# Frequency layer: inverse transform as even and odd half rows, residual and maximum in one instruction, activations scaled by 2048

## The edit

The inverse matmuls of a pair, 12 of 256 columns, become 12 of 128: the even part of a row goes to one half of the PSUM row and the odd part to the other (the tables have 128 columns instead of 256, and the edge terms follow). The matmul that adds the edge terms comes first. ACT copies the odd halves from PSUM to SBUF; DVE then makes the left half row as even + odd and the right one, in reversed order, as even - odd. One `tensor_tensor_reduce` adds x and takes the maximum, where a `scalar_tensor_tensor` and a `tensor_reduce` did. ACT's normalisation moves behind its two conversions. x1 and x2 now hold x times 2048 (XSCALE x WSCALE, WSCALE being 32 now), so that the frequency layer needs no scaling of the sum beyond the one constant of the instruction; in layers 0 and 1 the add multiplies x and takes PSUM as its second operand.

```diff
@@ -30,7 +30,8 @@
 FIN = 8
 LEVELS = 127.0
 AHEAD = 8
-XSCALE, WSCALE, RSCALE = 64.0, 16.0, 16.0
+XSCALE, WSCALE, RSCALE = 64.0, 32.0, 16.0
+UNIT = XSCALE * WSCALE
 
 DSCALE, ZSCALE = 16.0, 8.0
 MSCALE, YSCALE = 64.0, 0.5
@@ -79,11 +80,13 @@
     re[0] = 1 / W
     im = -2 * np.sin(th * np.outer(k[1:], half)) / W
     im[127] = -((-1.0) ** w) / W
-    inverse = np.stack([re, im], 1).reshape(128, 512)
+    inverse = np.stack([re, im], 1)[:, :, 0:128].reshape(128, 256)
     t["idft"] = CSCALE * inverse
     split["idft16"] = ISCALE * inverse
     wave = th * np.outer(k[1:128], w)
-    t["bias_rows"] = CSCALE * np.stack([(1 + (-1.0) ** w + 2 * np.cos(wave).sum(0)) / W, -2 * np.sin(wave).sum(0) / W])
+    rows = CSCALE * np.stack([(1 + (-1.0) ** w + 2 * np.cos(wave).sum(0)) / W, -2 * np.sin(wave).sum(0) / W])
+    near, far = rows[:, 0:128], rows[:, :127:-1]
+    t["bias_rows"] = np.concatenate([(near + far) / 2, (near - far) / 2], 1)
 
     h = np.arange(H)
     phi = np.stack([np.ones(H), np.cos(th * h), np.sin(th * h), h == 0])
@@ -97,7 +100,7 @@
     for d in range(3):
         cd, sd = np.cos(th * (d - 1)), np.sin(th * (d - 1))
         turn = np.array([[1, 0, 0], [0, cd, sd], [0, -sd, cd]])
-        rot[f2 < 3, :, d] = turn[:, f2[f2 < 3]].T / (XSCALE * RSCALE)
+        rot[f2 < 3, :, d] = turn[:, f2[f2 < 3]].T * UNIT / (XSCALE * RSCALE)
     t["turns"] = rot.reshape(128, 9)
     own = np.zeros((128, 48))
     own[p[f2 < 3], (p % 64)[f2 < 3]] = 1.0 / (XSCALE * RSCALE)
@@ -757,9 +760,9 @@
                 for j in range(2):
                     out = ys[:, slot, 2 * j:2 * j + 2, :]
                     dve.wait_ge(conv_done, at * 2 + j + 1 + FREE)
-                    nc.vector.scalar_tensor_tensor(out=out, in0=ps[(2 * k + j) % BANKS][:],
-                                                   scalar=1.0 / (XSCALE * WSCALE),
-                                                   in1=xs[:, x_slot(e, q), 2 * j:2 * j + 2, :],
+                    nc.vector.scalar_tensor_tensor(out=out, in0=xs[:, x_slot(e, q), 2 * j:2 * j + 2, :],
+                                                   scalar=1.0 if circular else UNIT,
+                                                   in1=ps[(2 * k + j) % BANKS][:],
                                                    op0=ALU.mult, op1=ALU.add).then_inc(evac, 1)
                 for j in range(2):
                     dve.wait_ge(evac, at * 2 + j + 1 + OUT)
@@ -1024,8 +1027,9 @@
         xt = sb("xt", [128, 2, 2, 2, 2, 128], F16)
         z = sb("z", [128, 2, 2, 2, 2, COLS], F16)
         yt = sb("yt", [128, 2, 2, 2, 2, 128], F16)
-        dft16, idft16 = sb("dft16", [128, 2, 2, NK], F16), sb("idft16", [128, 2, 2, W], F16)
-        dft, idft = sb("dft", [128, 2, W]), sb("idft", [128, 2, W])
+        dft16, idft16 = sb("dft16", [128, 2, 2, NK], F16), sb("idft16", [128, 2, 2, 128], F16)
+        dft, idft = sb("dft", [128, 2, W]), sb("idft", [128, 2, 128])
+        both, odd_part = sb("both", [128, 2, W]), sb("odd_part", [128, 2, 2, 128])
         brow, low_rows = sb("brow", [2, W]), sb("low_rows", [128, 1])
         ut, u48, zu, du = sb("ut", [128, 96]), sb("u48", [48, W]), sb("zu", [128, COLS]), sb("du", [128, W])
         cpq, cpq_high, first = sb("cpq", [128, 2 * W], F16), sb("cpq_high", [128, W], F16), sb("first", [128, W], F16)
@@ -1048,7 +1052,7 @@
         y_high, y_low = sem("y_high"), sem("y_low")
         i_done = sem("i_done")
         i_evac = sem("i_evac")
-        measured = sem("measured")
+        measured, unfolded, odd_done = sem("measured"), sem("unfolded"), sem("odd_done")
         per_sample = sem("per_sample")
 
         edge_product, edge_copy = sem("edge_product"), sem("edge_copy")
@@ -1134,14 +1138,13 @@
                     pe.wait_ge(bias_done, 1)
                 for b in range(2):
                     to = ps_i[:, k % 2, 256 * b:256 * b + 256]
+                    nc.tensor.matmul(to, adds[:, 2 * k + b, :], cpq[:, e * W:e * W + W], start=True, stop=False)
+                    if k == 0 and b == 0:
+                        nc.tensor.matmul(to, first_row[:], first[:], start=False, stop=False)
                     for i in range(2):
                         for n, (d, w) in enumerate(PASSES):
-                            nc.tensor.matmul(to, yt[:, k % 2, d, b, i, :], idft16[:, w, i, :],
-                                             start=i == 0 and n == 0, stop=False)
-                    if k == 0 and b == 0:
-                        nc.tensor.matmul(to, first_row[:], first[:], start=False, stop=False)
-                    last = nc.tensor.matmul(to, adds[:, 2 * k + b, :], cpq[:, e * W:e * W + W],
-                                            start=False, stop=True)
+                            last = nc.tensor.matmul(to[:, 128 * i:128 * i + 128], yt[:, k % 2, d, b, i, :],
+                                                    idft16[:, w, i, :], start=False, stop=i == 1 and n == 2)
                 last.then_inc(i_done, 1)
 
             def edges(t, part):
@@ -1164,8 +1167,8 @@
                 else:
                     pe.wait_ge(edge_copy, 5 * t + 4)
                     for i in range(2):
-                        last = nc.tensor.matmul(ps_c[:, 0:W], du[:, 128 * i:128 * i + 128], idft[:, i, :],
-                                                start=i == 0, stop=i == 1)
+                        last = nc.tensor.matmul(ps_c[:, 128 * i:128 * i + 128], du[:, 128 * i:128 * i + 128],
+                                                idft[:, i, :], start=True, stop=True)
                     last.then_inc(edge_product, 1)
 
             def step(u, k, first, last):
@@ -1210,6 +1213,12 @@
                 act.wait_ge(i_done, t * PAIRS + k + 1)
                 nc.scalar.activation(yt[:, k % 2, 0].rearrange("p b i m -> p (b i m)"), ps_m[:, k % 2], ACT.Copy,
                                      scale=YSCALE / (ZSCALE * MSCALE)).then_inc(y_high, 1)
+
+            def odd_halves(t, k):
+                act.wait_ge(i_done, t * PAIRS + k + 1 + 2)
+                act.wait_ge(unfolded, (t * PAIRS + k + 1) * 2)
+                nc.scalar.activation(odd_part[:, k % 2], ps_i[:, k % 2].rearrange("p (b f w) -> p b f w", b=2, f=2)[:, :, 1],
+                                     ACT.Copy).then_inc(odd_done, 1)
 
             def store(t, k):
                 if k % 2:
@@ -1252,14 +1261,15 @@
             def step(u, k, first, last):
                 edge_part(u, k, first, last, 0)
                 stage(each(high), u, k, 0, first, N)
+                stage(each(spectra), u, k, 2, first, N)
+                edge_part(u, k, first, last, 1)
+                stage(each(mixed), u, k, 3, first, N)
+                edge_part(u, k, first, last, 2)
                 if k + 2 < N:
                     each(normalise)(u, k + 2)
                 elif not last:
                     each(normalise)(u + 1, k + 2 - N)
-                stage(each(spectra), u, k, 2, first, N)
-                edge_part(u, k, first, last, 1)
-                stage(each(mixed), u, k, 3, first, N)
-                edge_part(u, k, first, last, 2)
+                stage(each(odd_halves), u, k, 4, first, N)
                 stage(each(store), u, k, 5, first, N)
 
             normalise(0, 0)
@@ -1303,6 +1313,7 @@
             dve.sem_inc(i_evac, FREE)
             dve.sem_inc(z_low, 1)
             dve.sem_inc(y_low, 2)
+            dve.sem_inc(unfolded, 4)
             nc.vector.memset(z[:], 0.0).then_inc(cleared, 1)
             nc.vector.memset(zu[:], 0.0).then_inc(cleared, 1)
             dve.wait_ge(cleared, 2)
@@ -1339,16 +1350,18 @@
 
                 slot, j = k // 2 % SLOTS, k % 2
                 out = ys[:, slot, 2 * j:2 * j + 2]
-                dve.wait_ge(i_done, t * PAIRS + k + 1 + 2)
+                dve.wait_ge(odd_done, t * PAIRS + k + 1)
+                even, odd = ps_i[:, k % 2].rearrange("p (b f w) -> p b f w", b=2, f=2)[:, :, 0], odd_part[:, k % 2]
+                nc.vector.tensor_tensor(both[:, :, 0:128], even, odd, ALU.add).then_inc(unfolded, 1)
+                nc.vector.tensor_tensor(both[:, :, 255:127:-1], even, odd, ALU.subtract).then_inc(unfolded, 1)
                 if j == 0:
                     dve.wait_ge(stored[slot], (t * 2 + k // 2 // SLOTS + 1) * 32)
-                nc.vector.scalar_tensor_tensor(out=out, in0=ps_i[:, k % 2].rearrange("p (b w) -> p b w", b=2),
-                                               scalar=1.0 / (YSCALE * ISCALE),
-                                               in1=xs[:, k % XS], op0=ALU.mult, op1=ALU.add
-                                               ).then_inc(i_evac, 1)
+                hold(dve, unfolded, (t * PAIRS + k + 1) * 2 + 4, gate)
+                nc.vector.tensor_tensor_reduce(out=out, in0=both[:], in1=xs[:, k % XS], scale=1.0 / UNIT,
+                                               scalar=-3.0e38, op0=ALU.add, op1=ALU.max,
+                                               accum_out=peaks[:, 0, k:k + 1]).then_inc(i_evac, 1)
```

(5 more changed lines are left out.)

## The program it belongs to

```python
def _L2_conv_ref(x, w_real, w_imag, b_real, b_imag):
    X = jnp.fft.rfftn(x, axes=(-2, -1), norm='backward')
    Xr, Xi = (jnp.real(X), jnp.imag(X))
    wr = jnp.transpose(jnp.flip(w_real, axis=(-2, -1)), (1, 0, 2, 3))
    wi = jnp.transpose(jnp.flip(w_imag, axis=(-2, -1)), (1, 0, 2, 3))
    Yr = _rconv(Xr, wr) - _rconv(Xi, wi) + b_real[:, None, None]
    Yi = _rconv(Xr, wi) + _rconv(Xi, wr) + b_imag[:, None, None]
    Y = lax.complex(Yr, Yi)
    return jnp.fft.irfftn(Y, axes=(-2, -1), norm='backward')
...
x = x + _L0_conv_ref(_gn(x), L0_conv_weight, ...)
x = x + _L1_conv_ref(_gn(x), L1_conv_weight)
x = x + _L2_conv_ref(_gn(x), L2_conv_w_real, L2_conv_w_imag, L2_conv_b_real, L2_conv_b_imag)
x = x + _L3_conv_ref(_gn(x), L3_conv_weight_int8, ...)   # quantises by max(abs(its input))
```

## Where the time went without the edit

| | before |
|---|---|
| median of 3 runs | 6748.41 us |
| profiled execution | 6749.51 us |
| its span | 6747.7 us |
| granted TensorE clock, mean | 0.969 |
| PE busy | 6135.5 us (91%) |
| DVE busy | 5123.9 us (76%) |
| ACT busy | 3628.9 us (54%) |
| POOL busy | 1528.0 us (23%) |
| frequency layer, span of about | 3450 to 5850 us |

### Its profile

The page is one execution under the profiler, slowest core; times in us unless marked ns, Lnnn a source line. Parts: engine busy times, 40 slices in busy tenths (PEclk is TensorE's granted clock), DMA queues, the critical chain, the costliest instruction groups (busy, mean ns, idle before and its releaser), DMA issues. The chain is left out here.

```text
span 6747.7 us, 181498 instructions
## 1 busy us (share of the span) xinstructions
PE 6135.5 (91%) x63602; PEld 3846.9 (57%) x63602; DVE 5123.9 (76%) x8004; ACT 3628.9 (54%) x5338; POOL 1528.0 (23%) x1692
## 2 busy tenths in 40 slices
PE   5999999996999999999089999999999999969998
PEld 2444444442444444444078888888888888833333
DVE  5999899995666666655768777787878788878888
ACT  5666666643444444443145555555555555558888
POOL 2000000001000000000345555455555555500000
PEclk9999999998999999999589999999999999989999
DMA  5666666654666666664067777787777787879999
GB/s 176 222 215 219 222 217 214 221 187 156 204 201 198 202 203 198 200 201 164 2 153 167 160 160 161 159 166 156 168 158 163 159 169 164 170 251 369 371 371 347
DMA packets 1011933, 1342.99 MB, mean 199 GB/s; under 512 B 652781, under 2 KB 658159, under 8 KB 1010927
## 3 DMA queue, kind: packets, MB, share of 16 engines
q1 hardware_dynamic: 861806, 897.60, 49.7%
q10 hardware_dynamic: 149504, 437.14, 20.0%
HBM read 543.31 MB, written 536.87 MB: 160 GB/s over the span
## 5 line engine op out<-in xcount | busy, mean ns | idle before, releaser
L516 PE MATMUL c_ps<-c_xp,c_wt 128*128 128x512 f16 (+1 forms) x9216 | 2182.1, 382 | 143.6 <-DMA c_hp<-c_xp 74.0
L516 PEld LDWEIGHTS c_ps<-c_xp,c_wt 128*128 128x128 f16 x9216 | 894.1, 98 | 1241.3 <-issue 184.0
L1124 PE MATMUL fl_pm<-mix,fl_z 128*128 128x128 f16 (+1 forms) x24576 | 1150.0, 207 | 2.0 <-issue 2.0
L1124 PEld LDWEIGHTS fl_pm<-mix,fl_z 128*128 128x128 f16 x24576 | 1094.8, 99 | 59.2 <-issue 15.9
L760 DVE SCALAR_TENSOR_TENSOR c_ys<-c_ps,c_xs 128x512 f32<-128x512 f32 x1024 | 684.2, 686 | 536.0 <-PE c_ps L524 535.1
L524 PE MATMUL c_ps<-c_hp,c_wt 96*128 96x512 f16 (+1 forms) x3072 | 843.3, 383 | 0.0
L1139 PE MATMUL fl_pi<-fl_idft,fl_yt 128*128 128x256 f16 x6144 | 813.5, 273 | 0.0
L1289 POOL TENSOR_TENSOR fl_xp<-fl_sd,fl_xp 128x512 f16<-128x512 f32 x512 | 594.7, 1162 | 912.9 <-ACT fl_xp L1199 912.0
L1283 POOL TENSOR_TENSOR fl_sd<-fl_xn 128x256 f32<-128x256 f32 x1024 | 724.6, 729 | 302.6 <-ACT fl_xn L1243 232.1
L742 DVE TENSOR_TENSOR c_xp<-c_xf,c_xp 128x1024 f16<-128x1024 f32 x512 | 624.7, 1220 | 181.8 <-ACT c_xp L606 131.9
L766 DVE BATCH_NORM_STATS2 c_stats<-c_ys 128x6 f32<-128x512 f32 x1024 | 653.4, 680 | 0.0
(11 more groups left out here) (169 smaller groups left out, 7395.1 us busy)
## 6 DMA issues: line engine op xcount, KB each, us to landing
x<-c_ys ACTq DMA_DIRECT2D x512, 512.0 KB, 3.9
c_xs<-in_x SPq DMA_DIRECT2D x256, 512.0 KB, 4.2
c_xs<-x SPq DMA_DIRECT2D x256, 512.0 KB, 4.1
fl_xs<-x SPq DMA_DIRECT2D x1024, 128.0 KB, 3.0
x<-fl_ys ACTq DMA_DIRECT2D x512, 256.0 KB, 3.9
qc_xs<-x SPq DMA_DIRECT2D x256, 512.0 KB, 5.5
out<-qc_ys SPq DMA_DIRECT2D x256, 512.0 KB, 4.6
c_hp<-c_xp SPq DMA_DIRECT2D x1024, 32.5 KB, 2.4
```

Of the source, the lines that this page charges most:

```text
L516: nc.tensor.matmul(ps[i % BANKS][:, :, to], wt[:, we, w, :], xp[:, d, slot, 2 * j:2 * j + 2, frm], start=s == 1 and n == 0, stop=False)
L1124: last = nc.tensor.matmul(bank[:, i0:i1, h, :], z[:, k % 2, d, b, h, shift:shift + 128], mix[:, w, g, 64 * c0:64 * c1], start=shift == 1 a ...
```

## Timing with the edit

Slower: a run takes 4.2% more time than it did.

The changed kernel takes 7030.24 us, the median of 4 runs (7011.3 to 7050.32), against 6748.52 us before: a ratio of 1.0416 with a 95% interval of 1.0382 to 1.045, slower by 282 us. 6630 us and a gain of 120 us had been forecast.

What follows compares the result with a forecast made beforehand. PE bounds the frequency layer before, DVE after: 4.2 us of DVE plus 0.5 of stalls make 4.7 a pair instead of 4.97. Over 512 pairs that is 140 us, cut to 120: 6630 us, between 6530 and 6770.

Steps and rivals of the forecast that it cites:

- PE was the bound of the frequency layer: Frequency layer before the change: PE busy 954 of 1000 us, DVE 790; a pair takes 4.97 us.
- twelve matmuls of half width: PE's inverse matmuls in a step: save 12 x 0.054 = 0.65 us, so 4.48 becomes 3.83.
- The two unfolding instructions: DVE, two new instructions of 256 elements: between half of 0.69 and 0.47, put at 0.42 us each.
- the other layers keep their times: Layers outside the frequency layer: no change in time; the change acts in about 2400 of 6748 us.
- the price of the instruction with the maximum: DVE in the frequency layer: taken at 0.69 us, that of the add it replaces.
- way to the other side: Frequency layer: add with maximum 1.2 us, ACT wait 0.2 a step; pair 5.3, kernel about 6900 us; slower overall 0.17.
- 4.2 us of VectorE and 0.5 us of stalls: A frequency-layer pair: DVE's 3.93 - 0.67 + 0.84 + 0.1 = 4.2 us, plus 0.5 on top, giving 4.7.
- wait on itself: DVE in a frequency-layer pair: 0.1 us for its new wait on itself, counted within the 4.2.
- The 0.5 us: Frequency-layer pair: stalls around the edge terms remain in part, since ACT waits for PE; 0.5 us above DVE's 4.2.

## Afterwards

### Why the prediction was wrong

**What held.** The reading that PE was the bound of the frequency layer, and the size of what it would save: twelve matmuls of half width were put at 0.65 us a pair, and 0.62 were saved. The two unfolding instructions were put at 0.42 us each and measured 0.42 and 0.41. That the other layers keep their times held as well.

**The main cause.** PE lacked its transposed tiles. In 1000 us of the layer it waited 111.9 us for them against 9.3 before, 0.61 us a pair against 0.05, and that is nearly as much as its narrower matmuls saved (0.62). SyncE's queue holds the loads of x and the DMA transposes in one order. A load waits for a free slot of x, which VectorE's add of x for an earlier pair frees, and keeps the next transpose back meanwhile. With sixteen slots for x instead of eight, the slow add described below left in, PE's waits fell to 31.4 us and the kernel from 7030 to 6732 us, under the 6746 of the kernel before.

PE's account by pair: its own work fell by 0.41 us (0.62 less by the count of columns, some 0.2 of it given back by a lower clock), its waits for transposed tiles rose by 0.57, and its waits for VectorE to take a spectrum by 0.40 (from 0.09 to 0.49). The first is what sixteen slots took away; the second stayed, at 0.51.

**Why the same queue did no harm before.** The old kernel held its transposes back by nearly as much: they were issued 1.02 us on average after their tile was ready, now 1.17. But it had slack. By the program the result of one pair frees the load ahead of a transpose whose spectrum VectorE takes three steps later, which closes a loop. An estimate from the medians in the two traces: 0.25 us from the freed slot to the load, 1.6 from the load to the transpose, 1.6 (the least seen) from the landed tile to VectorE's start on its spectrum, and from there to the next freed slot 3.4 us, where it was 2.6 before. Without the landing these are 6.8 us now and 6.0 before. Three undisturbed steps last 13.4 us before (3 x 4.48) and 13.1 with sixteen slots, whose median step is 4.37 us, so that a landing may take 7.4 us before and 6.3 after. In the 1000 us no landing of 201 was over 7.4 before; 25 of 182 were over 6.3 after.

The landings became slower too, and why is the part that stays open. Over 2000 us of the layer the median went from 4.0 to 4.4 us and the longest from 7.6 to 9.7. The slow ones are those issued beside one of ScalarE's stores: of 182 transposes 45 were issued between 0.25 us before the start of a store and 1 us after it, and took 6.8 us on average to land, the others 4.0. Before they were 13 of 201, and with sixteen slots 13 of 202. So the changed timing also put transposes beside stores, and sixteen slots took them away from there. How much of the loss is the held queue and how much the stores was not isolated, since no run moved the stores alone.

**The step that failed first** was the price of the instruction with the maximum: the prediction took it at the 0.69 us of the add it replaces, which read one PSUM and one SBUF tile. It now reads two SBUF tiles and took 0.98 us, and 0.08 for the accumulator. The prediction did have a slow add as its way to the other side (1.2 us, 6900 us in all), but as the instruction's own price; it is a collision. With GpSimd idle at its start it took 0.69 us in 24 of 24 cases, otherwise 1.02 on average; with the unfolded tile in PSUM, and nothing else changed, it took 0.69 on average, GpSimd's low part went from 1.29 to 1.16 us, and the kernel from 7030 to 6803 us. That run took little of its time from the transposes: PE's waits for them fell from 0.61 to 0.49 us a pair, and its waits for VectorE from 0.49 to 0.27. So the slow add cost time through VectorE's own path too, beside the queue. The collision is what the Trainium skill describes on the page "SBUF — State Buffer", section "Who interferes with whom": a VectorE instruction with two inputs in SBUF reads the second one through a port that is shared with GpSimd, and contends with a GpSimd instruction that reads SBUF; which of the two waits is decided by the order of issue. The trace agrees: in two cases of it the one that started second was the longer, VectorE's by 0.63 us and GpSimd's by 0.10.

**The step that failed second, and weighs most,** was the sum "4.2 us of VectorE and 0.5 us of stalls", which put nothing for new waits. A pair took 4.32 us of VectorE, 0.19 of its wait on itself and 0.99 of other idling, 5.50 in all: of the 0.8 us that were missing 0.2 are work, 0.1 the wait, and 0.5 waiting on other engines. The 0.5 us had been taken from a kernel whose PE hardly ran dry (it idled 46 us in 1000), as the cost of the edge terms and the loop's turns; it says nothing of a kernel in which the waits of four engines close into loops. With sixteen slots for x the other idling was 0.48 us a pair, just what had been put: what was missing from the sum is the wait that goes through the slots of x. (The terms left with sixteen slots are 4.29 us of VectorE and 0.19 of its wait on itself, 4.95 in all, so even then the slow add kept the forecast from coming true.) VectorE had idled 210 us in 1000 before, and idled 214 after: taking the bound off PE didn't give it to VectorE. Part of it is PE's clock: in one step, after 3.94 us of idling, it was granted 0.50, and the transform took 1.51 us instead of 0.88 and the mixing 3.83 instead of 2.20, so that stall cost another 2.3 us; the mean clock of the stretch fell from 0.99 to 0.94.

**Other explanations.** ScalarE's normalisation, which the change moved too, was worth 20 us: moved back alone the kernel took 7010 us. The one instruction for add and maximum without folding took 6756 us, 0.17% over the kernel before, since PE was the bound and VectorE's 0.57 us a pair were of no use. With sixteen slots for x and the unfolded tile in PSUM together the folded kernel took 6661 us, 1.4% or 94 us less than before, where 120 us had been forecast for the folding without either. Not all of the 94 need be the folding's, since the kernel before wasn't timed with sixteen slots; it waited only 9.3 us in 1000 for transposed tiles. Putting each transpose ahead of its load, with eight slots, brought PE's waits for transposed tiles down to 37.7 us but made ScalarE wait 193.5 us for x, and took 7288 us.

### What to carry to other kernels

When work moves to an engine that isn't the bound, ask what its last instruction of a step frees, what stands in the queue behind the DMA that waits for this, and beside which other transfers that DMA will then be issued; work that lengthens a loop of waits costs time though no engine is full. A VectorE instruction that reads two SBUF tiles beside a busy GpSimd is to be priced with the collision (here 0.69 to 1.02 us), and a free PSUM bank takes it away. Idle time of TensorE costs more than its own length where it also brings the clock down.

### What the runs showed of the hardware

- `tensor_tensor_reduce` ran as two instructions, the main one (0.69 us for 128 x 512 f32, PSUM and SBUF or SBUF alone with GpSimd idle) and a read of the accumulator (0.08 us): the maximum then costs 0.08 us in place of the 0.67 of a reduction of its own.
- SBUF against SBUF, the same instruction took 1.02 us on average (up to 1.69) when GpSimd was running at its start. Which of the two is longer depends on which started first.
- An f32 `tensor_tensor` of 128 x 256 with one operand in PSUM took 0.42 us, and 0.41 with its output in reversed order; with its output in PSUM 0.43 and 0.42.
- DMA transposes of the same size landed in 3.0 to 9.7 us in the changed kernel, median 4.4. Those issued between 0.25 us before the start of a store and 1 us after it took 6.8 us on average, the others 4.0 (45 and 137 in 1000 us); in the kernel before 6.2 and 4.2 (13 and 188).
- After 3.94 us without work TensorE was granted the lower level of its clock (0.50, 1.2 GHz), and 0.55 on average for the 4 us of mixing behind the transform.
